# One program of steps for attention and cross-attention, the second starting at step 34 of the first

### What is the reference?

```python
x = _layernorm(x + attn(x))            # 8 heads of 64, rope, compressed + selected + windowed mix, gated
x = _layernorm(x + xattn(x, ctx, ctx)) # 16 heads of 8 over ctx_1024, each sequence of 64 by itself
x = _layernorm(x + ffn(x))             # top-2 of 8 experts, SwiGLU, hidden 256

# attn: q = rmsnorm(rope(h @ w_qc @ w_qup)); k = rmsnorm(rope(h @ w_k)); v = h @ w_v
#   mixed = g0 * comp_out + g1 * sel_out + g2 * sw_out ; y = (mixed @ w_out_group) @ w_out
# xattn: scores = q k^T / sqrt(8); softmax; p v; @ Wo + bo
# ffn: w = softmax of the two best gate logits; sum_e w_e * (swiglu(t @ w1_e + b1_e) @ w2_e + b2_e)
```

### What was edited?

The two blocks become one. On every engine the steps of attention run from 0 to 41, and from step 34 on (on SyncE from step 31) each of them is followed by a step of cross-attention, whose step 0 stands at attention's step 34. Every engine runs cross-attention's set-up between attention's steps 33 and 34. SyncE waits for the store of an x1 tile before it loads it. Attention's large buffers become views of tensors that later stages fill later, and both stages share one PSUM tensor; cross-attention's query, key and value products move from bank 1 to bank 2, its gate transpose from bank 2 to bank 1. The loads of the later weights start at tile 18 and no longer at 23, and the row numbers that GpSimd writes into the dispatch rows are written at cross-attention's step 10.

```diff
+OWN_LAG, CROSS_LAG, OFFSET = 10, 28, 34
...
-def unrolled(slot, tiles, lags, unroll):
+def both(eng, own, cross, offset, tiles):
 
-    for s in range(tiles + lags):
-        slot((s // unroll, s % unroll, unroll, tiles))
+    at = lambda s: (s // 4, s % 4, 4, tiles)
+    slot = own(eng)
+    for s in range(offset):
+        slot(at(s))
+    next_slot, end = cross(eng)
+    for s in range(offset, offset + tiles + CROSS_LAG):
+        if s < tiles + OWN_LAG:
+            slot(at(s))
+        next_slot(at(s - offset))
+    end()
...
# attention: its buffers
+    tab, tab64, tab32, Pm, mT, wc, PT, xt, r = columns(
+        later.free_rows, 512 + TABLES["table"], TABLES["table64"], TABLES["table32"], 2 * H * D, 4 * P, 4 * P, 4 * P, 2 * P,
+        2 * P)
+    qk, ta = columns(later.keys, 40 * D, 9 * 32)
+    tb, KB, kd, qT, VB = columns(later.high, 9 * 32, 4 * W, 4 * D, 8 * P, 8 * P)
+    sq, xTt = columns(later.shifted, 18 * D, 2 * P)
+    E = later.weights.rearrange("p (b h d) -> p b h d", b=4, h=H)
...
# attention: SyncE
-                n = a.t - 7 - later.FILLS
+            n = a.t - 18
...
# cross-attention: PSUM
-    ps_q, ps_k = ps[:, 1, 0:P], ps[:, 1, P:2 * P]
-    ps_v = ps[:, 1, 2 * P:3 * P].rearrange("p (b f) -> p b f", b=2)
+    ps_q, ps_k = ps[:, 2, 0:P], ps[:, 2, P:2 * P]
+    ps_v = ps[:, 2, 2 * P:3 * P].rearrange("p (b f) -> p b f", b=2)
...
-    ps_t, ps_lg, ps_cnt = ps[:, 2, 0:P], ps[:, 7, 256:264], ps[:, 7, 336:344]
+    ps_t, ps_lg, ps_cnt = ps[:, 1, 0:P], ps[:, 7, 256:264], ps[:, 7, 336:344]
...
# cross-attention: SyncE
             if a.live:
+                a.wait_ring(sp, x1_stored, 16)
                 a.free(sp, x_turned, 4)
                 sp.dma_start(xa[:, a.u4, :], x1[a.t * P:a.t * P + P, :]).then_inc(xa_in[a.u4], 16)
...
# cross-attention: GpSimd
-        G.iota(R[:, :, :, P:P + 1]...)
-        pool.wait_ge(prepared, 4)
...
             if k.live:
                 k.wait(pool, ln_var)
+                if k.t == 0:
+                    G.iota(R[:, :, :, P:P + 1]...)
...
# build: one block, on every engine
-            first[1](pe)
+            both(pe, own[1], first[1], OFFSET, tiles)
             then[1](pe)
...
-            first[0](sp)
+            both(sp, own[0], first[0], OFFSET - 3, tiles)
             then[0](sp)
```

More of the change, by code:

```diff
@@ new lines, in attention @@
+    gg = sb("gg", [P, 2, D])
+    wg = sb("wg", [P, 3])
+    maskb = sb("maskb", [P, GW], BF16)
+    idb = sb("idb", [P, P], BF16)
+    halfneg = sb("halfneg", [P, 16])
+    ss = sb("ss", [P, 9])
+    ms = sb("ms", [P, 2, 10])
+    rinv = sb("rinv", [P, 4, 10])
+    mx = sb("mx", [P, H])
+    s5 = sb("s5", [P, 2, H, 5])
+    gl = sb("gl", [P, H, 3])
+    nbg = sb("nbg", [P, 3])
+    nb = sb("nb", [P, 2, H])
+    u3 = sb("u3", [P, H, 3])
+    mc = sb("mc", [P, H])
+    arg = sb("arg", [P, 2, H, 7])
@@ new lines, in attention @@
+    ex = sb("ex", [P, 2, H, 7])
+    den = sb("den", [P, 2, H, 3])
+    dg = sb("dg", [P, H, 3])
+    rdg = sb("rdg", [P, H, 3])
+    dd = sb("dd", [P, H, 3])
+    gs = sb("gs", [P, H])
+    wt = sb("wt", [P, H, 3])
+    pa = sb("pa", [P, 2, H])
+    pc = sb("pc", [P, 2, H, 2])
+    st = sb("st", [P, 6])
+    mv = sb("mv", [P, 2, 2])
+    ve = sb("ve", [P, 1])
+    rs = sb("rs", [P, 2])
+    xo = sb("xo", [P, 2, P])
+    flat = ps[:, 0:2, :].rearrange("p a b -> p (a b)")
+    ps_qk = flat[:, 0:9 * D].rearrange("p (h d) -> p h d", d=D)
@@ new lines, in attention @@
+    ps_qkv = flat[:, 0:10 * D].rearrange("p (h d) -> p h d", d=D)
+    ps_y = ps[:, 1, 256:256 + P]
+    ps_qT, ps_kT = ps[:, 2, :], ps[:, 3, 0:P]
+    ps_S = ps[:, 4:6, 0:GW]
+    ps_Sh = ps_S.rearrange("p a (h w) -> p a h w", w=W)
+    ps_PT, ps_mT = ps[:, 6, :], ps[:, 7, :]
+    loaded, factors_in = sem("loaded"), sem("factors_in")
+    made = sem("made")
+    prods, weights_kept = sem("prods"), sem("weights_kept")
+    xT_in, x_in, stored = ([sem(f"{k}{i}") for i in range(2)] for k in ("xT_in", "x_in", "stored"))
@@ new lines, in attention, with rstd @@
+    mixing, mixed, P_turned, PT_copied = sem("mixing"), sem("mixed"), sem("P_turned"), sem("PT_copied")
+    summed, mT_copied, y_done, y_added = sem("summed"), sem("mT_copied"), sem("y_done"), sem("y_added")
+    ln_var, ln_rstd, x1_done = sem("ln_var"), sem("ln_rstd"), sem("x1_done")
+    dve_n, pool_n = sem("dve_n"), sem("pool_n")
+    NLOAD = 2
+    def rstd(t):
+        if t + 7 < tiles:
+            return rinv[:, (t + 7) % 4, 9:10], inv_rms, t + 8
+        return rs[:, t % 2:t % 2 + 1], ln_rstd, t + 8 - tiles
@@ new lines, in sync, with slot @@
+    def sync(sp):
+        sp.dma_start(tab32[:, :], table32).then_inc(factors_in, 16)
+        loads = [(tab[:, 512:], table), (tab64[:, :], table64)]
+        assert len(loads) == NLOAD
+        for dst, src in loads:
+            sp.dma_start(dst, src).then_inc(loaded, 16)
+        def slot(at):
+            a = Tile(at, 0)
+            n = a.t - 18
+            if a.live and 0 <= n < len(later.loads):
+                dst, src = later.loads[n]
+                sp.dma_start(dst, src).then_inc(later.loaded, 16)
+            if a.live and 6 <= a.t < 6 + later.FILLS:
+                c = a.t - 6
+                if c == 0:
+                    sp.wait_ge(later.pattern_made, 2)
+                sp.dma_start(disp[c * later.CHUNK:(c + 1) * later.CHUNK, :].rearrange("(p j) d -> p (j d)", p=P),
+                             later.pattern).then_inc(later.filled, 16)
+            if a.live and a.t == 6 + later.FILLS:
+                sp.dma_start(disp[8 * CAP:, :].rearrange("(p j) d -> p (j d)", p=P), later.pattern[:, 0:2 * ROW]).then_inc(later.filled, 16)
+            if a.live:
+                a.free(sp, projected, 2)
+                sp.dma_start(xTt[:, a.u2, :], xT[:, bass.ds(a.t * P, P)]).then_inc(a.ring(xT_in), 16)
+            b = Tile(at, 1)
+            if b.live:
+                b.wait(sp, kqv_copied)
+                sp.dma_start(v_dram[bass.ds(b.t * P, P), :], qk[:, b.u4, 9, :]).then_inc(b.ring(v_kept), 16)
+            e = Tile(at, 5)
+            if e.live:
+                e.wait_ring(sp, v_kept, 16)
+                e.free(sp, summed, 4)
+                for q in range(2):
+                    for h in range(2):
+                        sp.dma_start(VB[D * h:D * h + D, e.u4, q, D * h:D * h + D],
+                                     v_dram[bass.ds(e.t * P + D * q, D), :]).then_inc(e.ring(v_spread), 16)
+            f = Tile(at, 7)
+            if f.live:
+                f.free(sp, y_added, 2)
+                sp.dma_start(xt[:, f.u2, :], x[bass.ds(f.t * P, P), :]).then_inc(f.ring(x_in), 16)
+            g = Tile(at, 10)
+            if g.live:
+                g.wait(sp, x1_done)
+                sp.dma_start(x1[bass.ds(g.t * P, P), :], xo[:, g.u2, :]).then_inc(g.ring(stored), 16)
+        return slot
@@ new lines, in tensor, with output_product, slot @@
+    def tensor(pe):
+        pe.wait_ge(factors_in, 16)
+        nc.tensor.matmul(ps_qT, wqcT[:, :], wqup[:, :], start=True, stop=True).then_inc(prods, 1)
+        pe.wait_ge(loaded, 16 * NLOAD)
+        pe.wait_ge(weights_kept, 1)
+        def output_product():
+            for c in range(4):
+                g, f = c // 2, (c % 2) * P
+                last = nc.tensor.matmul(ps_mT[:, c * P:(c + 1) * P], wogT[:, g, f:f + P], wout[:, g, :],
+                                        start=True, stop=True)
+            last.then_inc(prods, 1)
+        def slot(at):
+            a, d, e, h, k = (Tile(at, n) for n in (0, 3, 4, 7, 8))
+            if h.live:
+                h.wait(pe, mixed)
+                h.free(pe, PT_copied, 1)
+                for c in range(4):
+                    last = nc.tensor.transpose(
+                        ps_PT[:, c * P:(c + 1) * P],
+                        Pm[:, h.u2, 2 * c:2 * c + 2, :].rearrange("p h d -> p (h d)"), idf[:, :])
+                last.then_inc(P_turned, 1)
+            if e.live:
+                if e.t == 0:
+                    pe.wait_ge(made, 1)
+                e.wait(pe, qT_copied)
+                e.wait(pe, k_means)
+                e.free(pe, exped, 1)
+                for j in range(2):
+                    nc.tensor.matmul(ps_S[:, j, :], idb[:, :], maskb[:, :], start=True, stop=False,
+                                     skip_group_check=True)
+                for c in range(4):
+                    for g in range(2):
+                        for q in range(2):
+                            last = nc.tensor.matmul(
+                                ps_Sh[D * q:D * q + D, g, c, :],
+                                qT[D * g:D * g + D, e.u2, c, D * q:D * q + D],
+                                KB[D * g:D * g + D, e.u2, q, :],
+                                start=False, stop=True, skip_group_check=True)
+                last.then_inc(scored, 1)
+            if d.live:
+                d.wait(pe, roped)
+                d.wait(pe, k_normed)
+                d.free(pe, qT_copied, 1)
+                d.free(pe, kT_copied, 1)
```

(166 more changed lines are left out.)

630 lines of the change are left out of this document (168 added, 462 removed).

### Where does the old version spend its time?

The page is one execution under the profiler, slowest core; times in us unless marked ns, Lnnn a source line. Parts: engine busy times, 40 slices in busy tenths (PEclk is TensorE's granted clock), DMA queues, the critical chain, the costliest instruction groups (busy, mean ns, idle before and its releaser), DMA issues.

```text
span 683.4 us, 18186 instructions
## 1 busy us (share of the span) xinstructions
PE 541.9 (79%) x5384; PEld 418.3 (61%) x5384; DVE 503.9 (74%) x1696; ACT 439.1 (64%) x1319; POOL 444.8 (65%) x476
## 2 busy tenths in 40 slices
PE   7688788888886658799998978851699999998942
PEld 3456566666665535577765756641588888887820
DVE  3689889999998516778888797866476676678902
ACT  3799989999997427777775655420365555556722
POOL 6678777877886436565555776687667644557731
PEclk9889999999999958979999998885699999999986
DMA  2255656524432021001111110111423222262241
GB/s 58 87 181 205 215 188 223 188 72 117 112 100 51 27 82 32 25 24 48 37 36 37 52 32 25 37 48 51 95 75 86 74 70 67 75 185 57 68 122 57
DMA packets 72528, 58.48 MB, mean 86 GB/s; under 512 B 22866, under 2 KB 66012, under 8 KB 70386
## 3 DMA queue, kind: packets, MB, share of 16 engines
q1 hardware_dynamic: 67394, 48.06, 24.1%
q0 software_dynamic: 4608, 8.47, 3.7%
q10 hardware_dynamic: 432, 0.79, 0.3%
HBM read 26.39 MB, written 31.92 MB: 85 GB/s over the span
## 4 chain that ended last, share of the span: by engine, by line
PE 22%; issue 17%; POOL 17%; DVE 4%; ACT 2%; DMA 1%; SPq 1%; POOLq 0%; ACTq 0%; DVEq 0%
PE ps L1378 10%; POOL l_keys L1001 7%; PE ps L1403 5%; POOL disp_dram L775 4%; PE ps L1384 3%; PE ps L1414 2%; POOL l_rs L1008 2%; POOL x_xr L1013 2%; PE ps L1359 1%; POOL l_W1l L1017 1%; PE ps L1393 1%; DVE m_lin L1576 1%; PE ps L863 1%; POOL y_dram L1515 0%; SPq L1323 0%
## 5 line engine op out<-in xcount | busy, mean ns | idle before, releaser
L1515 POOL DMA_INDIRECT y_dram<-l_keys,m_blk x80 | 81.1, 1014 | 59.5 <-ACT l_keys L1467 39.7
L364 ACT ACTIVATE a_E<-a_ps,a_nb,a_rinv 128x64 f32<-128x64 f32 x256 | 99.6, 416 | 2.5 <-DVE a_nb L483 2.5
L775 POOL DMA_INDIRECT disp_dram<-l_R,x_pos x64 | 64.0, 999 | 17.5 <-issue 17.2
L449 POOL TENSOR_TENSOR a_rinv<-a_ms,a_halfneg 128x10 f32<-128x10 f32 (+1 forms) x32 | 63.2, 1976 | 5.4 <-DVE a_ms L499 3.1
L1001 POOL TENSOR_TENSOR l_keys<-x_kT,l_table 128x1024 f32<-128x1024 f32 x32 | 61.9, 1936 | 6.8 <-ACT x_kT L950 6.5
L1008 POOL TENSOR_TENSOR l_rs<-x_ve,l_halfneg 128x2 f32<-128x2 f32 x32 | 23.9, 748 | 58.7 <-DVE x_ve L1149 58.5
L416 POOL TENSOR_TENSOR a_Pm<-a_E,a_pa 128x512 f32<-128x512 f32 x32 | 33.3, 1042 | 37.7 <-DVE a_pc L575 37.7
L1576 DVE TENSOR_SCALAR m_lin<-ps 128x512 f32<-128x512 f32 x40 | 27.6, 691 | 39.8 <-PE ps L1384 39.7
L364 ACT ACTIVATION_READ_ACCUMULATOR a_E<-a_ps,a_nb,a_rinv 128x1 f32 x256 | 55.4, 216 | 0.0
L322 PE MATMUL a_ps<-a_tab,a_xTt 128*128 128x512 f32 x64 | 39.2, 698 | 19.4 <-DMA a_xTt<-in_xT 11.3
L1459 ACT ACTIVATE l_weights<-ps 128x512 f32<-128x512 f32 x40 | 23.8, 596 | 39.1 <-PE ps L1384 39.1
(11 more groups left out here) (229 smaller groups left out, 1750.6 us busy)
## 6 DMA issues: line engine op xcount, KB each, us to landing
disp_dram<-l_R SPq DMA_DIRECT2D x16, 1040.0 KB, 4.4
m_blk<-disp_dram SPq DMA_DIRECT2D x80, 65.0 KB
a_xTt<-in_xT SPq DMA_DIRECT2D x32, 64.0 KB, 3.9
a_VB<-v_dram SPq DMA_DIRECT2D x128, 16.0 KB, 2.2
a_xt<-in_x SPq DMA_DIRECT2D x32, 64.0 KB, 2.0
x_dram<-a_xo SPq DMA_DIRECT2D x32, 64.0 KB, 1.7
l_W1l<-in_w SPq DMA_DIRECT2D x4, 512.0 KB
x_xa<-x_dram SPq DMA_DIRECT2D x32, 64.0 KB, 1.9
```

The source lines that it names most:

```text
L364: last = nc.scalar.activation(E[:, e.u4, g, :], ps_Sh[:, g % 2, g // 2, 0:D], ACT.Exp, bias=nb[:, e.u2, g:g + 1], scale=rinv[:, e.u4, g:g ...
L449: G.tensor_tensor(rinv[:, b.u4, 0:w], ms[:, b.u2, 0:w], halfneg[:, 0:w], ALU.pow).then_inc(inv_rms, 1)
L775: nc.gpsimd.indirect_dma_start(out=disp[:, :], out_offset=bass.IndirectOffsetOnAxis(ap=pos[:, B, k_, j:j + 1], axis=0), in_=R[:, t, k_, :] ...
L1515: G_.indirect_dma_start(out=Y[:, :], out_offset=bass.IndirectOffsetOnAxis(ap=blk[:, (2 * q + j) % NB, P:P + 1].bitcast(I32), axis=0), in_= ...
```

### How fast was the old version?

| what | value |
| --- | --- |
| median time of the timed executions | 681.43 us |
| the profiled execution's own time, and its span | 685.19 us, 683.4 us |
| granted TensorE clock over the span, as a share of 2.4 GHz | 0.915 |
| busy: PE, PEld (weight load) | 541.9 us (79%), 418.3 us (61%) |
| busy: DVE (VectorE), ACT (ScalarE), POOL (GpSimd) | 503.9 us (74%), 439.1 us (64%), 444.8 us (65%) |
| attention, cross-attention and experts in the span | about 0 to 240 us, 242 to 480 us, the rest |

### Faster or slower?

Run time went down by 1.5%.

The changed kernel took 674.19 us (median of 4, 671.0 to 676.87), beside 682.28 us of the kernel before (4 executions): a ratio of 0.985, 95% interval 0.9807 to 0.9892. It is faster by 6 to 10 us.

A forecast was written before the change was run, and what follows sets the result against it. Nothing is full at the boundary: attention drains, then cross-attention fills from nothing. The terms 22.9 + 6 + 2.5 + 1.5 = 33 us save 9.5 us, about 3 us more follow, loads cost 1 us at most: 669 us, range 661 to 675.

The forecast's parts named there:

- the main cause: Boundary of the stages: 42.3 us (214.83 to 257.14) shrink to attention's own 22.9 us plus what cross-attention adds.
- cross-attention's work in the shared steps: Five shared steps: 1 to 1.5 us each, 6 us in all, plus 1.5 us for first weight splitting and key spreading.
- the early loads: Later weights loading five tiles earlier meet the fills of the dispatch buffer, worth 1 us at most.
- The boundary's sum: Up to cross-attention's first score maximum: 22.9 + 6 + 2.5 + 1.5 = 33 us, 9.5 us less than before.
- The set-up: Cross-attention's set-up at the boundary: its round between TensorE and VectorE adds 2 to 3 us.
- The 3 us behind the boundary: Next steps after the boundary: about 3 us more gained, TensorE coming up at full clock, attention's part almost empty.
- the strongest way to the slower side: Shared steps: stages hold each other up, later loads delay attention's input tiles; gain eaten, 684 us; slower by over 0.3% 0.04.

### Why was the prediction right, and where not?

The prediction gave 669 us, 661 to 675, for a kernel that measured 674.19 us at first, 0.8 us inside the upper end, and 678.34 us the second time, outside it (the kernel before then took 684.27 us). The direction and the main cause are as forecast. Two terms are mis-sized, cross-attention's work in the shared steps by some 5 us too much and the early loads by 4 us too little; they nearly cancel, and that the first median falls into the range is owed in part to this. A third term has about the right size for another reason.

**The main cause.** Attention's drain (its last steps, in which fewer and fewer tiles are left) and cross-attention's fill (its first ones), each of which left the engines half empty, now run in the same steps. From attention's score maximum of tile 29 to cross-attention's first there were 48.0 us and are now 34.8, 13.2 less. With cross-attention's step 0 put at attention's step 42, so that there is one block but no shared step, the stretch is 43.8 us and the kernel takes 682.6 us beside 683.77 of the kernel before. So 9.0 us come from the overlap, and 4.2 from the block boundary and the first tile that is already in. In the next seven tiles the kernel without shared steps is 1.3 us shorter than the changed one (36.5 against 37.9 us), so 7.7 of the 9.0 us are left there. Without the overlap the whole change brings nothing that can be measured.

**The boundary's sum, right in mechanism, off in size.** The prediction had 9.5 us less (its own terms give 9.4) up to cross-attention's first maximum, from attention's own 22.9 us plus 7.5 us for cross-attention's work in five shared steps and 2.5 us for the set-up. Attention's part from tile 31's maximum to its own step 39 was 16.85 us (220.91 to 237.76), and with cross-attention in it that part took 19.00: 2.15 us, and 0.25 us in the step before. The first shared step holds 0.8 us more, which stay when the set-up is moved out of it. So the 7.5 us were about 3. ScalarE's timeline of the changed kernel shows part of the reason:

```profile
241.24 0.60 ACT L383 ACTIVATE l_R<-ps 128x512 f32<-128x512 f32 x1 [1.23 <-PE ps L333]
241.74 0.27 ACT L940 ACTIVATE x_x1T<-ps 128x128 f32<-128x128 f32 x1
241.89 0.37 ACT L949 ACTIVATE x_kT<-ps,l_table 128x128 f32<-128x128 f32 x1
242.14 0.38 ACT L950 ACTIVATE x_qT<-ps,l_table 128x128 f32<-128x128 f32 x1
...
244.24 0.60 ACT L383 ACTIVATE l_R<-ps 128x512 f32<-128x512 f32 x1 [1.23 <-PE ps L333]
```

ScalarE stands 1.23 us ahead of each of attention's copies (L383), waiting for a product of attention; cross-attention's three copies (L940, L949, L950) follow back to back and mostly use up such idle time. TensorE had room as well: in attention's last 16.85 us before it was busy for 12.0 us, and in the 17.8 us that answer to them after for 15.9. Attention's steps there take 3.4 and 3.0 us between such copies, against 3.4 before. The prediction had these pieces lengthen a chain between TensorE and ScalarE.

**The set-up.** The prediction put 2 to 3 us on the round between TensorE and VectorE, and that is what it costs, though not where the sum has it: the sum starts at tile 30's maximum, and the set-up stands in the step that ends there. This step grew from 5.70 to 9.43 us, 3.7. TensorE, which runs ahead of VectorE, stood 3.34 us for the set-up, and the granted clock of the window from 218 to 224 us was 0.52. With the set-up moved into two later steps, where TensorE does not stand for it, that step took 6.52 us, 2.9 less, of which 0.9 came back where the set-up then stood. The Trainium skill, page "TensorE: Matmul & The Clock Gate", section "What's actually happening", says that the default state is the throttled one and that activity releases it; the trace agrees, with a granted clock of 0.50 from 220 to 222 us, behind TensorE's 3.34 us of waiting.

**The step that failed: "the weights that load five tiles earlier meet the fills of the dispatch buffer, worth 1 us at most".** The prediction gave no row for that size. They cost 5.0 us: the stretch from tile 15 to 18 grew from 19.4 to 24.4 us, and TensorE's waits for the input tile in all of attention from 11.3 to 16.3 us. With the loads put back to tile 23 the stretch took 19.4 us again. With the early loads alone, the kernel before had it at 24.4 us and was 2.9 us slower (0.5 to 5.3). The path goes through the input tile: its 64 KB are issued behind 1040 KB and 360 KB on SyncE's queue and land after 5.4 us and not 3.9, the projection waits 2.6 and 2.2 us for them, and behind the first wait it runs at a granted clock of 0.51, 2.06 us long where the one behind the second wait takes 1.12. The mean DMA share of a step does not show this: it was 0.67 in the first of these steps before and 0.85 after, but 1.02 in the 3 us ahead of the wait (118.64 to 121.64 us). Whether the tile waits for its place in the queue or for the DMA engines, which are full then, is open. The Trainium skill, page "DMA: Bandwidth & Descriptors", section "Queues, rings and completion order", says that on each DMA engine the descriptors of one issuing engine's queue are consumed in ring order. The later landing of the small transfer agrees with it, but full engines would give it as well; no run here issued the tile from another queue or ahead of the bulk.

**The 3 us behind the boundary, near in size, not for the reason given.** The prediction expected them of TensorE's coming up at full clock and of attention's part being almost empty. From cross-attention's tile 0 to tile 7 the changed kernel took 37.9 and 38.3 us, the kernel before 40.4: 2.1 to 2.6. But TensorE does not come up at a higher clock: in the first two of these steps the granted clock was 0.84 and 0.79 before, 0.82 and 0.81 after, and 0.70 and 0.60 in the second execution. From tile 0 to 5 nothing is won (23.4 us before, 23.1 and 23.7 after). All of it, 17.1 us against 14.7, lies between tiles 5 and 7, where attention has ended, and the kernel without shared steps has 14.7 us there too. 1.6 us of it are the step from tile 5 to 6, 8.13 us before and 6.54 after. VectorE's timeline there, before:

```profile
284.62 1.50 DVE L1176 TENSOR_SCALAR x_W1c<-l_W1l 128x512 uint32<-128x512 uint32 x1 [1.23 <-ACT l_W1h L973]
286.05 1.99 DVE L1056 TENSOR_SCALAR l_R<-x_r,x_mv,l_rs 128x256 f32<-128x256 f32 x1
```

and after:

```profile
276.01 0.53 DVE L1177 TENSOR_SCALAR x_W1c<-l_W1l 128x512 uint32<-128x512 uint32 x1 [1.24 <-ACT l_W1h L972]
276.46 1.36 DVE L1057 TENSOR_SCALAR l_R<-x_r,x_mv,l_rs 128x256 f32<-128x256 f32 x1
```

The same two instructions take 3.49 us before and 1.89 after, 1.6 less. Before, GpSimd's subtraction for the same weights starts at 284.57 us, just ahead of VectorE's first instruction; after, GpSimd first writes the row numbers (0.30 us, moved to this step by the change) and its subtraction starts at 276.22 us, behind VectorE's. In all six profiled executions with the row numbers there the step takes 6.54 us, in both without them 8.12 or 8.13. So this part is read as a change in who comes first, VectorE or GpSimd, and not as the clock; the move alone was not run.

**The sum.** 13.2 + 2.3 won and 5.0 lost are 10.5 us, where the prediction had 9.5 + 3 with 1 us at most for the loads. Measured by medians it is 8.1 us the first time and 5.9 the second, by the first ratio 10.2 (1.5% of 682.28), with 7.4 to 13.2 by its interval. The chain that was called the strongest way to the slower side, stages holding each other up and late input tiles, came true in its second half, the 5.0 us, and of its first half only in the set-up's wait, 2.9 us, not in every shared step. Both costs can be removed: with the loads late and the set-up moved the kernel took 669.45 us beside 678.34 us of the changed kernel. Why the changed kernel's two medians differ by 4 us, and how much of that is the clock, stays open.

### What carries over to other kernels?

Where one pipelined stage drains and the next fills, price the shared steps by idle time: small pieces of the next stage go into waits that the first one has anyway, and in this case cost about 3 us for six steps, while the same fill by itself held the boundary for some 20. What a merge brings along has to be priced by what is in flight just when each transfer or product is needed, not by average load: a set-up that makes a leading engine wait for a trailing one belongs in steps where nobody leads, and bulk loads do not belong ahead of a small transfer that the next step needs. Compare such kernels stretch by stretch between marks that occur once per tile, since totals of single executions here moved by 6 us and hid a 5 us cost that the marks showed in every kernel that has the early loads (3.9 to 5.4 us). And take a stretch whose time comes out as forecast apart before crediting the reason given for it: here some 2 us turned up where they were expected, in steps where the expected cause does not act.

### What did the runs show of the hardware that was not expected?

Two small things. A VectorE instruction that takes 0.33 us elsewhere (median) took 1.92 us once, in step 40, where both stages meet. Timeline of VectorE in the changed kernel:

```profile
252.55 1.92 DVE L516 TENSOR_SCALAR a_xo<-l_R,a_mv,a_rs 128x128 f32<-128x128 f32 x1
```

and of GpSimd:

```profile
252.31 2.08 POOL L999 TENSOR_TENSOR l_keys<-x_kT,l_table 128x1024 f32<-128x1024 f32 x1
```

VectorE's instruction starts 0.24 us after GpSimd's and ends 0.08 us after it (254.47 against 254.39). The pair just ahead of it does the same: VectorE's L1177 takes 1.48 us in place of 0.43 and ends at 252.63 us, GpSimd's L1018 at 252.35. VectorE is read as waiting for GpSimd; no experiment isolated it. The 1.6 us won between cross-attention's tiles 5 and 6 are read in the same way. The Trainium skill, page "SBUF — State Buffer", section "SBUF: two separate sides", tells of a pair of ports that VectorE and GpSimd share as an exclusive lock, and the ends of these instructions agree with it. The step between cross-attention's first two maxima took 5.6 us here and 4.4 before (3.8 with no shared steps).

And single steps come out long at half clock in places that differ from execution to execution: the step after cross-attention's tile 7 took 5.2 us in the changed kernel's first profile at a granted clock of 1.00, 8.3 us in its second at 0.59 and 9.1 us in the kernel with late loads at 0.50. In the kernel before it took 5.0 us, and the half clock fell into the step ahead of it (8.9 us at 0.50).
